# One slot earlier for the tree in VectorE's program

## The chip, the cores and the metric

The kernel runs on one core of a Trainium2 chip. The metric is the device time of one execution in microseconds. The core's engines work side by side and wait for each other through semaphores: TensorE (PE, with its weight loads shown apart as PEld), VectorE (DVE), ScalarE (ACT), GpSimd (POOL), and SyncE (SP), which issues the transfers.

## The reference

The input x is 32 batches of 256 tokens of 128 numbers, in float32. Each batch passes through attention and then through a soft decision tree, each with a norm before it, a norm behind it and a residual:

```
x = x + layernorm(attention(layernorm(x)))   # 16 heads of 8, causal softmax, output weights w_o
x = x + layernorm(tree(layernorm(x)))
tree(x): gate = sigmoid((x Wq^T) routers^T)           # 255 gates per token
         lp = product over 8 levels of gate or 1-gate # 256 leaf probabilities
         return (lp @ leaf_values) Wout_w^T + Wout_b
```

The part that matters here is `lp`: from 255 gates of a token, level by level (1, 2, 4 ... 128 nodes), the probabilities of its 256 leaves. Each level multiplies the level before by the gate and by one minus the gate.

## The kernel before

The work is a software pipeline written out by hand. A step has 12 slots, and each engine's program is a loop over steps and slots. One batch enters per step. Each piece of work has a time, counted in slots from the batch's start (the table of `T_` and `J_` names, lines 63 to 82); the piece stands in slot `time % 12`, and the batch that it then works on is `time // 12` steps old. So one step holds pieces of about eight batches, and 39 steps in all are run.

- **Scores.** Each batch has ten units of score matrices twice: once to find row maxima (`smax`, two PSUM banks in turn) and once for the exponentials (`sexp`, two banks). TensorE writes unit n of both; VectorE reduces `smax` into `mx` (lines 740 to 752), ScalarE exponentiates `sexp` into `probs` (line 612). The units 0 to 4 of the maxima stand in slots 4 to 8, the units 5 to 9 in slots 10, 11, 0, 1 and 2. TensorE begins unit n only when VectorE has done the maxima of unit n-2 (the semaphore `max_done`).
- **Single jobs.** Eleven small matrix jobs use three PSUM banks `misc` in turn, one per slot. Those named below: `J_Z` in slot 3 (the tree's gates; ScalarE then writes them as `u`, line 583), `J_O` in slot 4 (the attention output turned; VectorE takes reciprocals `rden`, line 718, and divides, `onorm`, line 780), `J_OT` in slot 6 (`onorm` turned, line 936), `J_XT` in slot 9 (`xn` turned, line 898) and `J_LPT` in slot 10, which turns the finished leaf probabilities (lines 965 and 966) and waits for the whole tree of the batch.
- **The tree.** `tree_level(b, k)` (line 668) makes level k on VectorE. Level 0 takes two small operations and waits for `u`; the levels 1 to 6 take two `scalar_tensor_tensor` operations each (lines 682 and 686); level 7 takes one, which writes `right`. Each level waits for the one before. `T_TREE + k // 2` is the time of level k, so two levels share a slot: the even one ahead of that slot's maxima, the odd one at the slot's end.
- **GpSimd** does the norms' `rstd` (line 402) with small helpers, and two residual sums of 128x256: `x` (line 428) and `outb` (line 442).
- **SyncE** sends the parts of queries and keys to DRAM and brings them back stacked for the scores, twelve transfers per batch (lines 360 and 363); TensorE's unit 0 waits for them.

Of the kernel before, what the change touches and what calls it, by code (L numbers as in the profile page):

```python
# [43 lines left out]
LEVELS = 8  # L44
# [32 lines left out]
T_LN2_STATS, T_LN2_NORM, T_X1 = 68, 70, 69  # L77
T_LN3_STATS = 71
J_X1T, J_Z = 72, 75
T_TREE = 77  # L80
J_LPT, J_RET = 82, 86
T_LN4_STATS, T_LN4_NORM, T_OUT, T_STORE = 86, 88, 88, 90

# [77 lines left out]
def sandwich_kernel(nc, x, w_qkv, w_o, Wq, routers, leaf_keys, leaf_values, Wout_w, Wout_b, out):  # L161
# [3 lines left out]
    with ExitStack() as ctx:  # L165
# [450 lines left out]
        def _(dve):  # L616
# [41 lines left out]
            def stats_of(k, b, src):  # L658
                for t in range(2):
                    nc.vector.bn_stats(stats[k][b.two][:, t, :], src[:, t, :]).then_inc(stats_done[k], 1)  # L660

            def aggregate(k, b):
                for t in range(2):
                    dve.wait_ge(stats_done[k], b.count(2, t + 1))
                    dve.nop(nofuse=True)
                    nc.vector.bn_aggr(mv[k][b.two][:, t, :], stats[k][b.two][:, t, :]).then_inc(mv_ready[k], 1)  # L666

            def tree_level(b, k):


                U, L, n = u[b.two], tree[b.two], 2**k
                if k == 0:
                    dve.wait_ge(u_ready, b.count(1, 1))
                    if b.has(2):
                        dve.wait_ge(lpT_ps, b.count(1, -1))
                    nc.vector.tensor_scalar(L[:, :, 2:3], U[:, :, 0:1], -1.0, 1.0, ALU.mult, ALU.add
                                            ).then_inc(tree_step, 1)
                    nc.vector.tensor_scalar(L[:, :, 3:4], U[:, :, 0:1], 1.0, None, ALU.add).then_inc(tree_step, 1)
                    return
                dve.wait_ge(tree_step, b.count(TREE, 2 * k))  # L680
                if k < LEVELS - 1:
                    nc.vector.scalar_tensor_tensor(  # L682
                        out=L[:, :, 2 * n:4 * n:2], in0=U[:, :, n - 1:2 * n - 1], scalar=1.0,
                        in1=L[:, :, n:2 * n], op0=ALU.subtract, op1=ALU.mult, reverse0=True).then_inc(tree_step, 1)
                dst = L[:, :, 2 * n + 1:4 * n:2] if k < LEVELS - 1 else right[b.two][:, :, :]
                nc.vector.scalar_tensor_tensor(  # L686
                    out=dst, in0=U[:, :, n - 1:2 * n - 1], scalar=1.0,
                    in1=L[:, :, n:2 * n], op0=ALU.add, op1=ALU.mult).then_inc(tree_step, 1)

            for st in steps():  # L690
                for slot in range(SLOTS):
# [30 lines left out]
                    if b:  # L722
                        dve.wait_ge(x1_ready, b.count(1, 1))
                        stats_of(2, b, x1[b.four])
                    for k in range(0, LEVELS, 2):
                        b = st.batch(slot, T_TREE + k // 2)
                        if b:
                            tree_level(b, k)
# [55 lines left out]
                    b = st.batch(slot, T_LN3_STATS)  # L784
                    if b:
                        aggregate(2, b)
                    for k in range(1, LEVELS, 2):
                        b = st.batch(slot, T_TREE + k // 2)
                        if b:
                            tree_level(b, k)  # L790
# [258 lines left out]
```

## Time and profile before

| | |
|---|---|
| median of 3 runs | 540.55 us (539.28 to 542.24) |
| the profiled execution | 539.7 us |
| its span, first to last instruction | 537.9 us |
| busy share of the span: TensorE, ScalarE, VectorE, GpSimd | 87%, 81%, 78%, 34% |
| TensorE's mean granted clock | 0.951 |
| steady step, from reciprocal to reciprocal | 302.91 to 317.68 us, 14.77 us |

The difference between the profiled execution's time and its span, 1.8 us, lies around the kernel. From about 82 us on a step repeats with the same period until about 465 us; before that the pipeline fills, behind it it drains. So one step in the middle, read closely, stands for most of the kernel. The timeline used below is that of the step around 302 to 317 us.

### The profile page before, as it was taken

The numbers are of one execution on the slowest core, as the hardware profiler recorded it, in microseconds if no ns is written. First come the engines' busy times: TensorE is split into PE (matmuls) and PEld (weight loads), VectorE is DVE, ScalarE is ACT, GpSimd is POOL, SyncE is SP. The second block draws the span as 40 slices with busy tenths as digits, with TensorE's granted clock in tenths as the row PEclk, the third lists the DMA queues.
The fourth block names the chain that finished last, engine by engine and source line by source line (L and its number), as shares of the span: only waits on it lengthen the run. The fifth ranks groups of instructions, "written<-read, shape, count | busy, mean of one in ns | idle before, by whom it ended". The sixth has DMA issues, their size and how long they took to land.

```text
span 537.9 us, 23649 instructions
## 1 busy us (share of the span) xinstructions
PE 468.9 (87%) x9075; PEld 326.4 (61%) x9075; DVE 417.4 (78%) x1468; ACT 436.1 (81%) x1226; POOL 180.9 (34%) x402
## 2 busy tenths in 40 slices
PE   3488888999999999999999999999999999989962
PEld 2355556666666666666666676666666666666641
DVE  2666778888898888888888988888888889877332
ACT  2324688889998888898899998988988999888852
POOL 7000022333333333333333333333333333223341
PEclk9656899999999999999999999999999999999975
DMA  2333333333333333333333333333333333220000
GB/s 78 98 99 101 113 99 96 99 101 104 100 100 102 101 112 111 97 99 101 101 104 100 98 102 102 111 113 101 94 102 103 103 96 94 89 73 14 13 10 20
DMA packets 59586, 49.11 MB, mean 91 GB/s; under 512 B 11090, under 2 KB 53330, under 8 KB 59474
## 3 DMA queue, kind: packets, MB, share of 16 engines
q1 hardware_dynamic: 58480, 47.14, 29.3%
q8 instruction: 72, 1.18, 0.9%
q10 hardware_dynamic: 994, 0.46, 0.3%
q14 instruction: 40, 0.33, 0.2%
HBM read 30.02 MB, written 16.78 MB: 87 GB/s over the span
## 4 chain that ended last, share of the span: by engine, by line
PE 51%; DVE 33%; issue 7%; ACT 3%; POOL 2%; SPq 2%; ACTq 1%; DMA 0%; POOLq 0%; DVEq 0%
PE misc L795 19%; PE smax L795 13%; PE pvps L795 7%; DVE mx L745 6%; DVE tree L686 5%; DVE mx L752 4%; DVE tree L682 4%; DVE mx L740 3%; PE sexp L795 3%; DVE mx L748 3%; PE misc L965 2%; PE misc L952 2%; PE misc L928 2%; DVE onorm L780 2%; DVE right L686 2%
## 5 line engine op out<-in xcount | busy, mean ns | idle before, releaser
L612 ACT ACTIVATE probs<-sexp 128x512 f32<-128x512 f32 x320 | 188.8, 594 | 3.7 <-PE sexp L795 3.0
L740 DVE TENSOR_REDUCE mx<-smax 128x2 f32<-128x512 f32 x128 | 87.8, 688 | 53.2 <-PE smax L795 53.0
L795 PE MATMUL smax<-kd,qs 48*64 48x256 bf16 (+3 forms) x2048 | 126.9, 235 | 0.0
L795 PE MATMUL sexp<-qs,kd 51*64 51x256 bf16 (+3 forms) x2048 | 123.7, 231 | 0.0
L795 PE MATMUL pvps<-probs,vaug 128*32 128x256 f32 (+3 forms) x2048 | 96.7, 307 | 0.0
L795 PE MATMUL smax<-mask,identb 64*64 64x256 bf16 (+1 forms) x640 | 89.3, 276 | 6.1 <-DMA qs<-spill 2.9
L402 POOL TENSOR_TENSOR rstd<-vare,neghalf 128x2 f32<-128x2 f32 x128 | 89.1, 696 | 10.0
L795 PEld LDWEIGHTS smax<-kd,qs 48*64 48x64 bf16 x2048 | 88.5, 110 | 0.5
L795 PE MATMUL sexp<-identb,mask 64*64 64x256 bf16 (+1 forms) x640 | 87.8, 271 | 0.0
L795 PEld LDWEIGHTS sexp<-qs,kd 51*64 51x64 bf16 x2048 | 86.3, 108 | 0.0
L745 DVE TENSOR_REDUCE mx<-smax 128x2 f32<-128x384 f32 x128 | 70.9, 554 | 11.4 <-PE smax L795 11.1
L795 PEld LDWEIGHTS smax<-mask,identb 64*64 64x64 bf16 x640 | 34.8, 105 | 52.0 <-issue 20.9
L795 PEld LDWEIGHTS pvps<-probs,vaug 128*32 128x32 f32 x2048 | 51.1, 109 | 23.1 <-issue 12.7
L399 POOL TENSOR_TENSOR vare<-msq,eps 128x2 f32<-128x2 f32 x64 | 12.8, 199 | 153.9 <-ACT square L483 153.9
L399 POOL TENSOR_TENSOR vare<-mv,eps 128x2 f32<-128x2 f32 x64 | 12.5, 195 | 148.5 <-DVE mv L666 148.5
L682 DVE SCALAR_TENSOR_TENSOR tree<-u,tree 128x4 f32<-128x4 f32 (+2 forms) x192 | 46.1, 240 | 3.7
L965 PE MATMUL misc<-ident,tree 128*128 128x128 f32 x64 | 17.0, 291 | 33.3 <-DVE right L686 33.3
L752 DVE TENSOR_REDUCE mx<-smax 128x4 f32<-128x512 f32 x64 | 43.9, 685 | 1.5 <-PE smax L795 1.5
L583 ACT ACTIVATE u<-misc,rstd 128x256 f32<-128x256 f32 x64 | 26.8, 470 | 19.4 <-PE misc L795 19.4
L795 PE MATMUL misc<-xT,wqk 128*128 128x256 f32 x128 | 39.8, 438 | 1.8 <-ACT xT L448 1.8
L686 DVE SCALAR_TENSOR_TENSOR tree<-u,tree 128x4 f32<-128x4 f32 (+2 forms) x192 | 38.8, 202 | 0.0
L483 ACT ACTIVATE square<-misc 128x128 f32<-128x128 f32 x128 | 33.6, 273 | 5.9 <-PE misc L795 5.8
(110 smaller groups left out, 1000.7 us busy)
## 6 DMA issues: line engine op xcount, KB each, us to landing
spill<-parts SPq DMA_DIRECT2D x32, 384.0 KB, 2.7
kd<-spill SPq DMA_DIRECT2D x64, 96.0 KB
qs<-spill SPq DMA_DIRECT2D x64, 96.0 KB
xin<-in_L_attn_x_dram SPq DMA_DIRECT2D x32, 128.0 KB, 2.6
kd<-spill SPq DMA_DIRECT2D x64, 64.0 KB
qs<-spill SPq DMA_DIRECT2D x64, 64.0 KB
out_dram<-outb SPq DMA_DIRECT2D x32, 128.0 KB, 1.9
kd<-spill SPq DMA_DIRECT2D x64, 32.0 KB
```

What stands on the lines that cost most here:

```text
L399: nc.gpsimd.tensor_tensor(vare[k][two][:, :], variance, eps[:, :], ALU.add).then_inc(step, 1)
L402: nc.gpsimd.tensor_tensor(rstd[k][two][:, :], vare[k][two][:, :], neghalf[:, :], ALU.pow).then_inc(step, 1)
L483: nc.scalar.activation(square[:, k // 2, b.two, t, :], src[:, 128 * t:128 * t + 128], ACT.Square, scale=float(D) ** -0.5, accum_out=msq[k] ...
L583: last = nc.scalar.activation(u[b.two][:, t, :], misc[slot % MISC_BANKS][:, GATES * t:GATES * t + GATES], ACT.Tanh, scale=rstd[2][b.two][: ...
L612: nc.scalar.activation(probs[b.two][:, n, :], sexp[n % 2][:, :], ACT.Exp, scale=float(DK) ** -0.5).then_inc(exp_done, 1)
L682: nc.vector.scalar_tensor_tensor(out=L[:, :, 2 * n:4 * n:2], in0=U[:, :, n - 1:2 * n - 1], scalar=1.0, in1=L[:, :, n:2 * n], op0=ALU.subtr ...
L686: nc.vector.scalar_tensor_tensor(out=dst, in0=U[:, :, n - 1:2 * n - 1], scalar=1.0, in1=L[:, :, n:2 * n], op0=ALU.add, op1=ALU.mult).then_ ...
L740: nc.vector.tensor_reduce(mx[b.two][:, first:first + 2, 3], S.rearrange("p (h t) -> p h t", h=2), AX_X, ALU.max).then_inc(max_done, 1)
L745: nc.vector.tensor_reduce(mx[b.two][:, first:first + 2, 2], S.rearrange("p (h t) -> p h t", h=2)[:, :, 0:192], AX_X, ALU.max)
L752: nc.vector.tensor_reduce(mx[b.two][:, first:first + 4, 1], S.rearrange("p (h t) -> p h t", h=4), AX_X, ALU.max).then_inc(max_done, 1)
L795: return nc.tensor.matmul(dst, lhsT, rhs, start=start, stop=stop, skip_group_check=True)
L965: nc.tensor.transpose(bank[:, 256 * t:256 * t + 128], tree[b.two][:, t, HALF:2 * HALF], ident[:, :])
```

## The change

`T_TREE` goes from 77 to 76, so the levels 0 and 1 move from slot 5 to slot 4, the levels 2 and 3 to slot 5, 4 and 5 to slot 6, 6 and 7 to slot 7. Level 7 also moves within its slot: it is no longer at the slot's end but right behind level 6, ahead of the maxima.

```diff
-T_TREE = 77
+T_TREE = 76
@@ VectorE's loop, ahead of the slot's maxima
-                    for k in range(0, LEVELS, 2):
+                    for k in (0, 2, 4, 6, 7):
                         b = st.batch(slot, T_TREE + k // 2)
                         if b:
                             tree_level(b, k)
@@ VectorE's loop, at the slot's end
-                    for k in range(1, LEVELS, 2):
+                    for k in (1, 3, 5):
                         b = st.batch(slot, T_TREE + k // 2)
                         if b:
                             tree_level(b, k)
```

Only VectorE's order changes; the other engines' programs are the same. The head of the tree in VectorE's program, in any step of the middle, before the change (`rden` is the reciprocal of slot 4, `mx` the maxima, the first two `tree` rows are level 0, the pairs of 682 and 686 one level each, with 2, 4, 8 ... nodes as the last size):

```order
L718 RECIPROCAL rden<-misc 128x32
L740 TENSOR_REDUCE mx<-smax 128x2
L780 TENSOR_TENSOR onorm<-misc,rden 128x256
L676 TENSOR_SCALAR tree<-u 128x2
L678 TENSOR_SCALAR tree<-u 128x2
L740 TENSOR_REDUCE mx<-smax 128x2
L682 SCALAR_TENSOR_TENSOR tree<-u,tree 128x2x2
L686 SCALAR_TENSOR_TENSOR tree<-u,tree 128x2x2
```

And the same place on VectorE after it:

```order
L718 RECIPROCAL rden<-misc 128x32
L676 TENSOR_SCALAR tree<-u 128x2
L678 TENSOR_SCALAR tree<-u 128x2
L740 TENSOR_REDUCE mx<-smax 128x2
L780 TENSOR_TENSOR onorm<-misc,rden 128x256
L682 SCALAR_TENSOR_TENSOR tree<-u,tree 128x2x2
L686 SCALAR_TENSOR_TENSOR tree<-u,tree 128x2x2
L682 SCALAR_TENSOR_TENSOR tree<-u,tree 128x2x4
```

Level 0 went ahead of the maxima of unit 0 and of the division, and the levels 1 and 2 ahead of the maxima of unit 1. The tree's tail on VectorE before the change, from the maxima of unit 3 (lines 745 and 748) to those of unit 5 (line 740):

```order
L745 TENSOR_REDUCE mx<-smax 128x2
L748 TENSOR_REDUCE mx<-smax 128x2
L682 SCALAR_TENSOR_TENSOR tree<-u,tree 128x2x32
L686 SCALAR_TENSOR_TENSOR tree<-u,tree 128x2x32
L682 SCALAR_TENSOR_TENSOR tree<-u,tree 128x2x64
L686 SCALAR_TENSOR_TENSOR tree<-u,tree 128x2x64
L752 TENSOR_REDUCE mx<-smax 128x4
L686 SCALAR_TENSOR_TENSOR right<-u,tree 128x256
L740 TENSOR_REDUCE mx<-smax 128x2
```

And after the change, from the levels 5 and 6 on:

```order
L682 SCALAR_TENSOR_TENSOR tree<-u,tree 128x2x32
L686 SCALAR_TENSOR_TENSOR tree<-u,tree 128x2x32
L682 SCALAR_TENSOR_TENSOR tree<-u,tree 128x2x64
L686 SCALAR_TENSOR_TENSOR tree<-u,tree 128x2x64
L686 SCALAR_TENSOR_TENSOR right<-u,tree 128x256
L745 TENSOR_REDUCE mx<-smax 128x2
L748 TENSOR_REDUCE mx<-smax 128x2
L752 TENSOR_REDUCE mx<-smax 128x4
```

The maxima of the units 3 and 4 stood ahead of the tree's last operation and now stand behind it.

## Rows read from the trace of the kernel before

**Rows 1.** The list of waits: engine, line, waited for, us in total, times, longest.

```profile
PE misc L965 <- DVE right L686: 33.3, 30, 4.3
```

**Rows 2.** Windows, one step: length, then each engine's busy time; clock, DMA.

```profile
302.91:317.68 14.77, 13.80 (x291) 9.61 (x283) 12.65 (x46) 13.40 (x39) 5.36 (x12) 1.00 0.33 102
```

**Rows 3.** Timeline of VectorE, 303 to 311 us: start, us, what, [idle before <-releaser].

```profile
303.16 0.69 DVE L740 TENSOR_REDUCE mx<-smax 128x2 f32<-128x512 f32 x1
303.77 0.41 DVE L780 TENSOR_TENSOR onorm<-misc,rden 128x256 f32<-128x256 f32 x1
304.10 0.16 DVE L676 TENSOR_SCALAR tree<-u 128x2 f32<-128x2 f32 x1
...
304.85 0.43 DVE L682 SCALAR_TENSOR_TENSOR tree<-u,tree 128x4 f32<-128x4 f32 x1
...
305.39 0.17 DVE L682 SCALAR_TENSOR_TENSOR tree<-u,tree 128x8 f32<-128x8 f32 x1
...
305.56 0.55 DVE L745 TENSOR_REDUCE mx<-smax 128x2 f32<-128x384 f32 x1
...
306.22 0.17 DVE L682 SCALAR_TENSOR_TENSOR tree<-u,tree 128x16 f32<-128x16 f32 x1
...
306.72 0.55 DVE L745 TENSOR_REDUCE mx<-smax 128x2 f32<-128x384 f32 x1
...
307.99 0.29 DVE L686 SCALAR_TENSOR_TENSOR tree<-u,tree 128x128 f32<-128x128 f32 x1
308.19 0.69 DVE L752 TENSOR_REDUCE mx<-smax 128x4 f32<-128x512 f32 x1
308.79 0.42 DVE L686 SCALAR_TENSOR_TENSOR right<-u,tree 128x256 f32<-128x256 f32 x1
310.49 0.69 DVE L740 TENSOR_REDUCE mx<-smax 128x2 f32<-128x512 f32 x1 [1.28 <-PE smax L795]
```

**Rows 4.** Timeline of TensorE in the same step.

```profile
304.37 0.44 PE L936 MATMUL misc<-ident,onorm 128*128 128x128 f32 x2
...
305.81 0.30 PE L795 MATMUL smax<-mask,identb 64*64 64x256 bf16 x2
...
306.92 0.30 PE L795 MATMUL smax<-mask,identb 64*64 64x256 bf16 x2
...
307.95 0.44 PE L898 MATMUL misc<-ident,xn 128*128 128x128 f32 x2
309.35 0.30 PE L965 MATMUL misc<-ident,tree 128*128 128x128 f32 x1 [0.97 <-DVE right L686]
```

**Rows 5.** Timeline of ScalarE in the same step.

```profile
302.26 0.84 ACT L583 ACTIVATE u<-misc,rstd 128x256 f32<-128x256 f32 x2 [0.60 <-PE misc L795]
```

**Rows 6.** Timeline of GpSimd in the same step.

```profile
303.35 0.69 POOL L402 TENSOR_TENSOR rstd<-vare,neghalf 128x2 f32<-128x2 f32 x1
304.11 0.20 POOL L406 TENSOR_TENSOR mr<-mv,rstd 128x2 f32<-128x2 f32 x1
...
304.54 0.73 POOL L442 TENSOR_TENSOR outb<-x,retn 128x256 f32<-128x256 f32 x1
...
309.94 0.72 POOL L428 TENSOR_TENSOR x<-xin,yn 128x256 f32<-128x256 f32 x1 [0.80 <-ACT yn L489]
```

**Rows 7.** Timeline of VectorE near the end, one operation of the tree.

```profile
493.84 0.73 DVE L686 SCALAR_TENSOR_TENSOR tree<-u,tree 128x4 f32<-128x4 f32 x1
```

**Rows 8.** Timeline of GpSimd at the same time.

```profile
493.82 0.73 POOL L442 TENSOR_TENSOR outb<-x,retn 128x256 f32<-128x256 f32 x1 [1.92 <-ACT retn L489]
```

**Rows 9.** Timeline of SyncE: the last stacked transfer of two batches, issue.

```profile
313.38 0.29 SPq L363 DMA_DIRECT2D qs<-spill  x1
...
476.47 0.29 SPq L363 DMA_DIRECT2D qs<-spill  x1
```

**Rows 10.** Timeline of TensorE: unit 0 of the same two batches.

```profile
317.35 0.24 PE L795 MATMUL smax<-mask,identb 64*64 64x128 bf16 x2
...
479.12 0.24 PE L795 MATMUL smax<-mask,identb 64*64 64x128 bf16 x2 [0.20 <-DMA qs<-spill]
```

## The prediction

> **What bounds the kernel now.** I read the list of waits first. TensorE is the busiest engine, and it has one wait of weight: its job that turns the leaf probabilities waits for the tree's last operation `right`, 30 times, 33.3 us in all [rows 1]. In the window of one steady step TensorE is busy 13.80 us of 14.77, ScalarE 13.40, VectorE 12.65, at a granted clock of 1.00 [rows 2]. So TensorE lacks about 1 us per step, and the timeline shows where: `xn` turned at 307.95 for 0.44, then nothing until 309.35, 0.97 us that `right` ends [rows 4]. VectorE's timeline is the other half: it works without a gap from the maxima of unit 0 at 303.16 to `right` at 308.79 plus 0.42, ends at 309.21, and then itself idles 1.28 us until TensorE has made unit 5 [rows 3]. The two engines wait for each other in turn once per step. 0.14 us pass from the end of `right` to the start of TensorE's job (309.21 to 309.35); I use this lag for every handover from VectorE to TensorE.
>
> The timeline shows this gap in 28 steps, in nearly all of them at 0.96 or 0.97: 28 x 0.97 = 27.2 us of the 33.3. The two others, the longest of 4.3 us among them, belong to the drain, where no maxima stand ahead of `right`.
>
> **What the change removes.** Two blocks of maxima stand ahead of `right` now and behind it afterwards: unit 3, which like unit 2 takes 306.22-305.56 = 0.66 us, and unit 4, 308.79-308.19 = 0.60 [rows 3]. That is 1.26 us off the path to `right`, more than the gap of 0.97, so TensorE itself is late next. No instruction is added and VectorE's sum is the same. The bound on the gain is therefore the gap: with 0.97 per step gone a step would last 13.80, which is also TensorE's busy time [rows 2]. The `xn` pair takes 0.44 together, though the first of the leaf job alone takes 0.30 [rows 4]: matmuls in a row overlap, so the job may start about 0.1 before the pair's end, and up to 1.05 may come back. That is the upper end.
>
> **What it adds: four handovers that become close.** I lay the new order over the old times of this step.
> - Level 0 begins where unit 0's maxima began, at 303.16. It needs `u`, which ends at 302.26+0.84 = 303.10 [rows 5]: just in time. Unit 0 takes 303.77-303.16 = 0.61, so the level-0 pair takes 304.85-0.61-304.10 = 0.14.
> - Unit 0 then runs 303.30 to 303.91 and `onorm` from 303.91 to 304.32. With the lag TensorE can turn it at 304.46; it does so at 304.37 now [rows 4]. Cost 0.1 us, on TensorE's path.
> - `onorm` passes VectorE on after 0.33 (304.10-303.77), so level 1 starts at 304.24 and level 2 at about 304.5, a quarter of a us later (the level-2 pair takes 305.56-305.39 = 0.17, and a level waits a little for the one before). GpSimd's `outb` starts at 304.54 and lasts until 305.27 [rows 6].
> - This is a collision that the trace shows today: level 1's first operation at 304.85 takes 0.43, to 305.28, just when `outb` ends, where level 2's takes 0.17 [rows 3, 6]. In the drain a level-1 operation, half the size of the one of 0.17, takes 0.73 beside `outb`: 493.84 to 494.57 against 493.82 to 494.55 [rows 3, 7, 8]. The tree's operations read two SBUF operands, and so does `outb`. The stall today is about 0.27; for the new place the bounds are 0 (level 2 done before `outb` starts) and 0.55 (blocked to its end). I take the upper one, since 304.5 is not ahead of 304.54 with its second operation. So level 2 ends with `outb`, at about 305.27.
> - Unit 1 then runs from 305.25 for 0.61 to 305.86, its result at 305.94. TensorE's unit 3 waits for it: 306.08 against 305.81, and 305.91 with the 0.1 above. TensorE is now 0.27 late.
> - The levels 3 and 4 take 306.72-306.22 = 0.50, unit 2 the 0.66: 307.02, its result at about 307.10. TensorE's unit 4 wants it at 306.92+0.27 = 307.19 and has it at 307.24: 0.32 late.
> - The levels 5 and 6 take 308.19-306.72-0.66 = 0.81, to 307.83. Level 7 must wait until level 6 has ended, 0.09 later than VectorE is free (307.99+0.29 against 308.19), so it runs from about 307.95 to 308.37. With the lag, 308.51. TensorE has `xn` done at 308.39+0.32 = 308.71 and can pass on at 308.6 to 308.7. `right` is no longer waited for.
> - Unit 3's maxima follow, done at about 309.04; unit 5 stands 0.56 behind TensorE's start of the leaf job, near 309.2. Level.
>
> So the job at 309.35 starts at about 308.6, and a step gains about 0.75 us; the bounds are 1.05 from above (no stall, no lag) and, below, what the rivals give.
>
> **A rule on the stall.** The Trainium skill, page "SBUF — State Buffer", section "SBUF: two separate sides", says that VectorE and GpSimd share one pair of ports, that the one that starts first holds it for its whole instruction, and that this hits VectorE's operations with two SBUF inputs or in a two-port mode. `outb` agrees. But the row of `mr` does not: it runs 304.11 to 304.31 on GpSimd while level 0 at 304.10 takes its plain 0.16 [rows 3, 6]. By the rule to the letter the long `rstd` at 303.35 would hold level 0 in its new place; that is the third rival below.
>
> **Other cover.** The queries and keys of the next batch are the next thing behind TensorE. Their last transfer is issued at 313.38 and unit 0 uses them at 317.35, 3.97 later; the batch whose unit 0 did wait had 479.12-476.47 = 2.65 [rows 9, 10]. So about 1.3 us of cover, and the step takes 0.75 of it: hidden in most steps. In the step of 479 the cover is gone already (a wait of 0.20), so that step gains nothing, and I set off 0.7 us in all for single transfers that land late, an estimate from the spread between these two batches. The sum `x` ends at 309.94+0.72 = 310.66 [rows 6]; VectorE's statistics of it will come to it earlier and wait some tenths, which its idle time of 1.28 covers. ScalarE with 13.40 us per step still fits into 14.0. The drain and the filling keep their order of latencies; I count 0.
>
> **Sum.** 27 steps x 0.75 = 20.25, less 0.7: 19.5 us. Against the profiled execution 539.7-19.5 = 520.2; it ran 0.85 below the median of the runs, against which it would be 521.0. I forecast 520.5.
>
> **Rivals.**
> 1. No stall by `outb`: level 2 is through before it, or `outb` waits instead. Then only the 0.1 of `onorm` is left, a step gains about 0.95, 27 x 0.95 = 25.7, less 1.5 for transfers as the cover shrinks: 515.5. For it: `outb` follows VectorE's own statistics, so the two race within 0.05 us. Against: in the drain GpSimd won such a race.
> 2. More of the close handovers slip, each by 0.1 to 0.2, or the transfers land late often. A step gains 0.3 to 0.6: 524 to 532. For it: four handovers lie within 0.1 us of need.
> 3. Level 0 meets `rstd`, 303.35 to 304.04, and is held: 0.88 later than I have it. `onorm` could be turned at 304.46+0.88 = 305.34, TensorE waits 0.97 there, and what the gap gave is gone: a step gains 0.1 at most, 28 x 0.08 = 2.2, 537.5. Against: the row of `mr`, and level 0 begins 0.19 ahead of `rstd`.
> 4. Slower: `u` comes late. Level 0 stands ahead of unit 0's maxima and of `onorm`, so whatever `u` is late by, TensorE's turn of `onorm` is late by, and with it every unit behind. The price is us for us, and from 0.75 us on the change loses; with 1.2 us a step loses 0.45, 28 x 0.45 = 12.6: 552. For it: ScalarE is busy 13.40 us and gets less time for it. Against: `u` waits 0.60 us for TensorE today [rows 5], so it follows TensorE, and that wait must be used up first.
> 5. The gap stays: something else than `right` held the job at 309.35. The lag of 0.14 speaks against it; 540.
>
> **How the numbers follow.** Forecast (517 to 524) 0.50; rival 1 0.22; rival 2 0.14; rival 3 0.05; rival 4 0.04; rival 5 0.05. About 0.5% (2.7 us) is what a measurement here can tell from no change. Faster by more: the first three and part of 5, 0.90; within: 0.06; slower: 0.04. The range runs from 513, the bound of 1.05 per step less the transfers, to 529, which takes in half of rival 2.
>
> **What would show it.** Right: the wait of TensorE's line 965 for `right` all but gone from the list, a steady step of 13.9 to 14.1 us, a level-2 operation of 0.5 to 0.7 us that ends with `outb`, VectorE's idle time ahead of unit 5 down from 1.28 to a few tenths, and new waits of its statistics for `x`. With no long level-2 operation and a step of 13.7 to 13.85 it is rival 1. Waits of TensorE for `onorm` near 1 us would be rivals 3 or 4, told apart by whether `u` or `rstd` ends ahead of level 0. Waits of unit 0 for transfers in many steps would make the forecast too low.

## The result and the profile after

| | before | after |
|---|---|---|
| median of 4 runs each | 539.91 us (538.53 to 542.24) | 515.63 us (515.0 to 516.86) |
| the profiled execution, its span | 539.7, 537.9 | 515.97, 514.2 |

The ratio is 0.9549, 95% interval 0.9509 to 0.9589: 24 us or 4.5% faster. The forecast was 520.5, in a range of 513 to 529. Of all runs in this document one, at 518.38 us in the last experiment, was a slow one, more than 1.5% above the fastest of its kernel, and is left out there.

Three rows of the list of waits of the kernel after (engine, line, waited for; us in total, times, longest):

```profile
DVE stats L660 <- POOL x L428: 23.8, 32, 2.9
...
PE smax L795 <- DMA qs<-spill: 8.8, 11, 3.5
...
PE misc L965 <- DVE right L686: 5.6, 2, 4.3
```

TensorE's wait for `right` went from 30 times and 33.3 us [rows 1] to two times, both in the drain. In its place VectorE's statistics wait for `x`, and TensorE's unit 0 waits for the queries in 11 cases (4 of them in the filling, the 3.5 among them; before, 3 cases in all). Such queries are called late below.

One undisturbed step after, by the windows view (columns as in [rows 2]):

```profile
288.06:301.74 13.68, 13.68 (x291) 9.63 (x283) 12.38 (x47) 12.99 (x39) 5.41 (x12) 1.00 0.38 109
```

14.77 us became 13.68 at the same granted clock of 1.00, and TensorE's row is busy in all of it. VectorE's timeline in this step, to be laid beside [rows 3]:

```profile
286.82 0.19 DVE L768 TENSOR_TENSOR mrest<-mx,mparts 128x32 f32<-128x32 f32 x1
...
287.27 0.19 DVE L773 TENSOR_TENSOR mparts<-mrest,mparts 128x32 bf16<-128x32 f32 x1
...
288.30 0.15 DVE L676 TENSOR_SCALAR tree<-u 128x2 f32<-128x2 f32 x1
...
289.62 0.17 DVE L682 SCALAR_TENSOR_TENSOR tree<-u,tree 128x8 f32<-128x8 f32 x1
289.70 0.16 DVE L686 SCALAR_TENSOR_TENSOR tree<-u,tree 128x8 f32<-128x8 f32 x1
...
292.46 0.42 DVE L686 SCALAR_TENSOR_TENSOR right<-u,tree 128x256 f32<-128x256 f32 x1
292.80 0.55 DVE L745 TENSOR_REDUCE mx<-smax 128x2 f32<-128x384 f32 x1
...
294.52 0.69 DVE L740 TENSOR_REDUCE mx<-smax 128x2 f32<-128x512 f32 x1 [0.36 <-PE smax L795]
...
295.86 0.49 DVE L660 BATCH_NORM_STATS2 stats<-x 128x6 f32<-128x128 f32 x2 [0.65 <-POOL x L428]
```

GpSimd (compare [rows 6]), ScalarE ([rows 5]) and TensorE ([rows 4]) in the same step:

```profile
286.40 0.69 POOL L402 TENSOR_TENSOR rstd<-vare,neghalf 128x2 f32<-128x2 f32 x1
...
289.69 0.77 POOL L442 TENSOR_TENSOR outb<-x,retn 128x256 f32<-128x256 f32 x1
```

```profile
287.40 0.84 ACT L583 ACTIVATE u<-misc,rstd 128x256 f32<-128x256 f32 x2 [0.59 <-PE misc L795]
```

```profile
289.58 0.41 PE L936 MATMUL misc<-ident,onorm 128*128 128x128 f32 x2
...
293.14 0.44 PE L898 MATMUL misc<-ident,xn 128*128 128x128 f32 x2
293.41 0.27 PE L965 MATMUL misc<-ident,tree 128*128 128x128 f32 x1
```

Counted from the start of `u` (302.26 before, 287.40 after), `right` ends at 5.48 instead of 6.95 us and the leaf job starts at 6.01 instead of 7.09: 1.08 earlier, overlapping the end of the `xn` pair. The maxima of unit 3 (292.80) stand behind it, and it is ready 0.53 us before its reader, of which the handover takes about 0.14. Here level 2 takes its plain 0.17 and 0.16.

**Where the 24 us are.** The leaf job of an early and of a late step, 27 steps apart, before:

```profile
87.92 0.30 PE L965 MATMUL misc<-ident,tree 128*128 128x128 f32 x1 [0.79 <-DVE right L686]
...
485.72 0.30 PE L965 MATMUL misc<-ident,tree 128*128 128x128 f32 x1 [1.16 <-DVE right L686]
```

and after:

```profile
86.03 0.27 PE L965 MATMUL misc<-ident,tree 128*128 128x128 f32 x1
...
461.08 0.33 PE L965 MATMUL misc<-ident,tree 128*128 128x128 f32 x1
```

The 27 steps took 397.80 us and take 375.05: 22.75 less, a mean of 13.89 after. The filling gave 1.89, the drain took 0.94; in sum 23.7, the difference of the spans. At 13.68 the 27 would take 369.4, so 5.7 us went into steps longer than that (up to 14.63). They show two disturbances. In eight of them an operation of level 2 is held: it meets `outb` and lasts until that ends. One such step, VectorE and GpSimd:

```profile
109.78 0.66 DVE L682 SCALAR_TENSOR_TENSOR tree<-u,tree 128x8 f32<-128x8 f32 x1
```

```profile
109.69 0.72 POOL L442 TENSOR_TENSOR outb<-x,retn 128x256 f32<-128x256 f32 x1
```

The operation ends where `outb` ends (110.44 and 110.41). In seven of the 27, unit 0 waits for its queries, and the whole step shifts. One case, on TensorE with the leaf jobs of the steps around it, and the transfer behind which these queries stood, in SyncE's timeline:

```profile
169.16 0.30 PE L965 MATMUL misc<-ident,tree 128*128 128x128 f32 x1
...
177.91 0.24 PE L795 MATMUL smax<-mask,identb 64*64 64x128 bf16 x2 [0.56 <-DMA qs<-spill]
...
183.55 0.27 PE L965 MATMUL misc<-ident,tree 128*128 128x128 f32 x1
...
197.31 0.27 PE L965 MATMUL misc<-ident,tree 128*128 128x128 f32 x1
```

```profile
172.95 1.75 SPq L360 DMA_DIRECT2D kd<-spill  x1
...
175.41 0.30 SPq L363 DMA_DIRECT2D qs<-spill  x1
...
297.35 0.47 SPq L360 DMA_DIRECT2D kd<-spill  x1
```

The issue of one part of the keys took 1.75 us where that of the same part takes 0.47 in the step at 297. So the last transfer left 1.3 us later than it would have behind an issue of 0.47, and unit 0 waits 0.56. The other late cases are not all of this kind. In the step of 315 no issue is long, and the last transfer itself came in late; SyncE and TensorE:

```profile
312.21 0.29 SPq L363 DMA_DIRECT2D qs<-spill  x1
```

```profile
315.63 0.24 PE L795 MATMUL smax<-mask,identb 64*64 64x128 bf16 x2 [0.47 <-DMA qs<-spill]
```

From issue to use that is 3.42 us, where 175.41 to 177.91 is 2.50.

The two disturbances are linked. A late unit 0 pushes the maxima of unit 0 back, and the tree's head with them, onto `outb`: six of the seven late steps have a held operation of level 1 or 2 as well. Five steps are held without a late query.

### The profile page after: what moved, and what is told of

Same layout as the page of the kernel before. It is cut to its first block, busy times and chain, and to the rows that moved or that the text cites. A ratio compares the mean times of both kernels' runs of the same rounds, so it can differ in the third digit from the quotient of the medians.

```text
span 514.2 us, 23649 instructions
## 1 busy us (share of the span) xinstructions
PE 466.1 (91%) x9075; PEld 326.2 (63%) x9075; DVE 417.5 (81%) x1468; ACT 428.3 (83%) x1226; POOL 182.7 (36%) x402
## 4 chain that ended last, share of the span: by engine, by line
PE 57%; SPq 14%; DVE 7%; issue 7%; ACT 6%; DMA 5%; POOL 3%; ACTq 1%; POOLq 0%; DVEq 0%
PE misc L795 20%; PE smax L795 14%; PE pvps L795 10%; SPq L360 6%; SPq L363 6%; DMA qs<-spill 5%; PE sexp L795 4%; PE misc L936 2%; PE misc L898 2%; SPq L347 1%; PE misc L952 1%; POOL rstd L402 1%; PE misc L928 1%; PE misc L965 1%; ACT probs L612 1%
## 5 line engine op out<-in xcount | busy, mean ns | idle before, releaser
L682 DVE SCALAR_TENSOR_TENSOR tree<-u,tree 128x4 f32<-128x4 f32 (+2 forms) x192 | 42.9, 223 | 3.6
L686 DVE SCALAR_TENSOR_TENSOR tree<-u,tree 128x4 f32<-128x4 f32 (+2 forms) x192 | 40.4, 211 | 0.0
L795 PE MATMUL misc<-xT,wqk 128*128 128x256 f32 x128 | 38.4, 426 | 2.0 <-ACT xT L448 2.0
L500 ACT ACTIVATE xn<-xin,nmr,rstd 128x128 f32<-128x128 f32 x64 | 28.1, 494 | 12.3 <-POOL nmr L409 12.3
```

Source lines behind the costliest of these rows:

```text
L500: nc.scalar.activation(xn[b.two][:, t, :], xin[b.eight][:, t, :], ACT.Identity, bias=nmr[b.two][:, t:t + 1], scale=rstd[0][b.two][:, t:t + ...
L682: nc.vector.scalar_tensor_tensor(out=L[:, :, 2 * n:4 * n:2], in0=U[:, :, n - 1:2 * n - 1], scalar=1.0, in1=L[:, :, n:2 * n], op0=ALU.subtr ...
L686: nc.vector.scalar_tensor_tensor(out=dst, in0=U[:, :, n - 1:2 * n - 1], scalar=1.0, in1=L[:, :, n:2 * n], op0=ALU.add, op1=ALU.mult).then_ ...
L795: return nc.tensor.matmul(dst, lhsT, rhs, start=start, stop=stop, skip_group_check=True)
```

## The experiments

The theory: one part alone does half, since each alone takes one block of maxima, that of unit 4, off the path to `right`, and only both together take off that of unit 3 too; the 13.68 us are TensorE's own; what is left over them is the stall by `outb` and the late queries. The rivals: only the earlier slot counts; level 2's stall follows from late queries; another handover holds the step. The edits shown are against the kernel after, save the first two, which are against the one before; every ratio is to the kernel before, run beside it (539.77 for the first four experiments, 540.10 for the others).

**The slot alone.**

```diff
-T_TREE = 77
+T_TREE = 76
```

> The tree starts at slot 76, but the last level stays at the end of its slot, behind the maxima of unit 3. Theory (every block of maxima that stands ahead of `right` costs its own time until TensorE's busy time bounds the step): unit 3 is back on the path, `right` ends about 0.6 us later than in the changed kernel's undisturbed steps (5.48 us after the start of `u`, so 6.1), TensorE's leaf job starts at 6.24 instead of 6.01, a step of 13.9 us, 519 to 522 us in all. Rival (only the tree's early start counts, the place of the last level is neutral): 515.6 us and TensorE does not wait for `right`.

Measured: 527.47 us (524.33 to 531.51, four runs), ratio 0.9772 (0.9716 to 0.9829). The waits, and leaf jobs on TensorE, the second of them that of the only steady step in which neither level 1 nor level 2 is held:

```profile
PE misc L965 <- DVE right L686: 15.6, 27, 4.3
```

```profile
129.77 0.30 PE L965 MATMUL misc<-ident,tree 128*128 128x128 f32 x1 [0.41 <-DVE right L686]
...
143.60 0.30 PE L965 MATMUL misc<-ident,tree 128*128 128x128 f32 x1
...
302.43 0.30 PE L965 MATMUL misc<-ident,tree 128*128 128x128 f32 x1 [0.42 <-DVE right L686]
```

TensorE still waits for `right`, 0.42 in nearly every step, but these are steps in which `outb` holds level 2 (0.73), so the wait alone does not show what the last level's place is worth. The third experiment has the same hold in its steady steps with the last level moved: 13.98 there against 14.40 here, neither with late queries, so the place is worth 0.42 beside a hold. The one step without a hold lasted 13.83 (143.60-129.77), 0.15 over the undisturbed 13.68, and its leaf job stood 6.16 behind the start of `u`, where the theory had 6.24. So the last level's place matters, and the rival that it does not is gone, though for the undisturbed step by a single one. The time was missed because the hold was not expected.

**The last level alone.**

```diff
-for k in range(0, LEVELS, 2):
+for k in (0, 2, 4, 6, 7):
...
-for k in range(1, LEVELS, 2):
+for k in (1, 3, 5):
```

> The tree starts at slot 77 as before, but its last level stands ahead of the maxima of unit 4. Theory: 0.60 us of maxima off the path, about 0.1 of it lost because the last level must wait for the one before, so 0.5 per step in 28 steps: 14 us, 526 us, and TensorE still waits for `right` about 0.45 us in each step. Rival (only the early start counts): 540 us.

Measured: 526.61 us (524.63 to 526.96), ratio 0.9745 (0.9715 to 0.9774). Waits, VectorE, TensorE:

```profile
PE misc L965 <- DVE right L686: 19.9, 30, 4.3
```

```profile
300.92 0.42 DVE L686 SCALAR_TENSOR_TENSOR right<-u,tree 128x256 f32<-128x256 f32 x1
301.26 0.69 DVE L752 TENSOR_REDUCE mx<-smax 128x4 f32<-128x512 f32 x1
```

```profile
301.49 0.30 PE L965 MATMUL misc<-ident,tree 128*128 128x128 f32 x1 [0.50 <-DVE right L686]
```

The gap of 0.97 is down to about 0.49, and a step lasts 14.28: with unit 4's maxima (0.60) behind `right` about half comes back, as the theory had it.

**The store of the output behind the stacked transfers**, which gives these a head start.

```diff
-T_LN4_STATS, T_LN4_NORM, T_OUT, T_STORE = 86, 88, 88, 90
+T_LN4_STATS, T_LN4_NORM, T_OUT, T_STORE = 86, 88, 88, 94
```

> The changed kernel with the output's store four slots later (94), so that SyncE issues it behind the twelve stacked transfers. Theory (the steps longer than 13.68 us begin with queries that land late, and the stall beside `outb` follows from that): the stacked transfers are issued 0.5 us earlier, waits of TensorE for them nearly vanish from the steady steps, nearly all steps are 13.7 us, 510 to 513 us. Rival (the stall beside `outb` is a race of its own, whatever the transfers do): 515 to 516 us, with as many second-level operations over 0.5 us as now, about 10.

Measured: 517.05 us (516.32 to 518.38), ratio 0.9578 (0.9551 to 0.9605): no gain over the kernel after. The waits, one step by windows, then VectorE and GpSimd:

```profile
PE smax L795 <- DMA qs<-spill: 4.5, 4, 2.3
```

```profile
290.06:304.04 13.98, 13.97 (x287) 9.72 (x283) 13.05 (x47) 13.15 (x39) 5.36 (x12) 1.00 0.37 108
```

```profile
291.57 0.17 DVE L682 SCALAR_TENSOR_TENSOR tree<-u,tree 128x8 f32<-128x8 f32 x1
291.66 0.73 DVE L686 SCALAR_TENSOR_TENSOR tree<-u,tree 128x8 f32<-128x8 f32 x1
```

```profile
291.64 0.73 POOL L442 TENSOR_TENSOR outb<-x,retn 128x256 f32<-128x256 f32 x1
```

Late queries became rare, from 11 cases to 4, three of them in the filling, and yet the steady steps last 13.98, with level 2 held in each. So level 2 can lose without any late query, and the theory's hope for a gain fell. This kernel is the forecast's regime in pure form: 14.77-13.98 = 0.79 per step. It also shows that a full TensorE row does not prove a bound by TensorE: 13.97 of 13.98 here, though 0.30 of the step can be taken away.

**The loads of x ahead of the stacked transfers**, the opposite push.

```diff
-T_LOAD = -9
+T_LOAD = -5
```

> The changed kernel with the input's load moved from slot 3 to slot 7, so that SyncE issues it ahead of the stacked transfers, which start some 0.45 us later. Theory (late queries): the undisturbed steps have 0.2 to 0.5 us of cover, so most steps now wait for queries, then meet `outb`: 13.9 to 14.2 us a step, 519 to 525 us. Rival (the transfers do not matter): 515 to 516 us.

Measured: 522.94 us (521.75 to 524.96), ratio 0.9686 (0.9646 to 0.9725). The waits:

```profile
PE smax L795 <- DMA qs<-spill: 14.1, 20, 2.5
```

Twenty late queries, and 7.3 us lost against the kernel after. Eighteen of them fall into the 27 steps, where there were seven. But operations of level 1 or 2 that last over 0.4 us rose with them, from 11 to 19 of the 27 steps, so the 7.3 us are the price of both.

**`outb` out of the tree's slots, and the store behind the stacked transfers.**

```diff
-T_LN4_STATS, T_LN4_NORM, T_OUT, T_STORE = 86, 88, 88, 90
+T_LN4_STATS, T_LN4_NORM, T_OUT, T_STORE = 86, 88, 92, 94
```

> The changed kernel with the sum `outb` four slots later (92), behind the `rstd` of slot 8 in GpSimd's program, where VectorE only reduces maxima, and its store at 94, behind the stacked transfers. Theory (two things lengthen a step beyond 13.68 us: `outb` holding a tree operation, and queries that land late): both go, no level-2 operation over 0.2 us, every steady step 13.65 to 13.75 us, about 27 x 0.2 = 5.5 us under the changed kernel: 509 to 511 us. Rival (something else makes the long steps): 514 to 516 us.

Measured: 510.88 us (509.66 to 515.85, six runs), ratio 0.9472 (0.9434 to 0.951) to the kernel before: 4.7 us under the kernel after, and the lowest median of all. The two were not run side by side; the intervals of their ratios to the kernel before just touch (0.9509 to 0.9589 for the kernel after). One step by windows, and its level 2:

```profile
275.95:289.63 13.68, 13.68 (x291) 9.63 (x283) 12.38 (x47) 12.99 (x39) 5.37 (x12) 1.00 0.37 108
```

```profile
277.49 0.17 DVE L682 SCALAR_TENSOR_TENSOR tree<-u,tree 128x8 f32<-128x8 f32 x1
277.58 0.16 DVE L686 SCALAR_TENSOR_TENSOR tree<-u,tree 128x8 f32<-128x8 f32 x1
```

Level 2 is never held, and the steady steps last 13.68 save three with late queries. (The profiled execution is the longest of the six.) VectorE's busy time fell by 13.05-12.38 = 0.67 against the kernel with the store alone moved, about the 0.57 of one held operation.

**`outb` out of the way, the store still ahead of the stacked transfers**, those of the next step.

```diff
-T_LN4_STATS, T_LN4_NORM, T_OUT, T_STORE = 86, 88, 88, 90
+T_LN4_STATS, T_LN4_NORM, T_OUT, T_STORE = 86, 88, 92, 102
```

> As the one before, but the store stays ahead of the stacked transfers, those of the next step (time 102). It leaves the transfers as late as in the changed kernel and takes only `outb` out of the tree's way. Theory: late queries alone cost a step what they are late by, with nothing added behind: steps of 13.68 us, with some of 13.7 to 14.3, about half of the 5.5 us comes back: 511 to 514 us. If late queries are nothing without the stall: as the one before, 509 to 511.

Measured: 517.15 us (512.79 to 519.4), ratio 0.9568 (0.9513 to 0.9622). Waits, and a step with late queries on TensorE:

```profile
PE smax L795 <- DMA qs<-spill: 11.4, 14, 3.7
```

```profile
308.39 0.27 PE L965 MATMUL misc<-ident,tree 128*128 128x128 f32 x1
...
316.98 0.24 PE L795 MATMUL smax<-mask,identb 64*64 64x128 bf16 x2 [0.51 <-DMA qs<-spill]
...
322.62 0.27 PE L965 MATMUL misc<-ident,tree 128*128 128x128 f32 x1
...
336.26 0.27 PE L965 MATMUL misc<-ident,tree 128*128 128x128 f32 x1
```

No operation of level 2 is held, and still nothing is gained: the step of 316 lasts 14.23 (322.62-308.39), the next one 13.64 (336.26-322.62). With the two kernels above this makes a square: store moved alone 517.05, `outb` moved alone 517.15, neither 515.63, both 510.88. By the totals either disturbance alone seems to cost as much as both. The traces do not bear that out, because the number of disturbed steps changes from corner to corner. Of the 27 steps of each profiled execution these are disturbed:

| | held at level 1 or 2 (over 0.4 us) | late queries, their waits in sum |
|---|---|---|
| neither moved | 11 | 7, 4.0 us |
| store alone | 25 | 1, 0.6 us |
| `outb` alone | 0 | 10, 6.4 us |

Step by step the two nearly add up, each counted with the step behind it. A late query alone, 0.51 at 316, makes the two steps 14.23+13.64-2x13.68 = 0.51 longer. A hold alone costs 0.30 per step where all are held (13.98-13.68). Both together, 0.56 late at 177 in the kernel after with level 1 held (0.57), cost 28.15-2x13.68 = 0.79 from 169.16 to 197.31: the 0.56 and 0.23 for the hold. So each corner with one disturbance gone had more of the other. Why `outb` moved alone had more late queries is open; the counts are of one execution each. The time was missed, since the number of late queries was set too low.

**Level 0 back behind the division**, on top of the fastest version.

```diff
-T_LN4_STATS, T_LN4_NORM, T_OUT, T_STORE = 86, 88, 88, 90
+T_LN4_STATS, T_LN4_NORM, T_OUT, T_STORE = 86, 88, 92, 94
...
-for k in (0, 2, 4, 6, 7):
+for k in (2, 4, 6, 7):
...
-for k in (1, 3, 5):
+for k in (0, 1, 3, 5):
```

> The kernel with `outb` at 92 and the store at 94, and level 0 back behind the maxima of unit 0 and the division, just ahead of level 1. Theory (level 0 in front delays `onorm` by its 0.14, and TensorE waits about 0.07 us for it in each step): TensorE turns `onorm` at 2.11 us after the start of `u` instead of 2.18, a step lasts 13.6 us, about 27 x 0.07 = 2 us under the kernel with level 0 in front. Rival (level 0 and 1 back to back wait for one another and the tree ends later, into TensorE's path): the same or up to 2 us slower.

Measured: 512.45 us (510.64 to 514.1, five runs), ratio 0.9483 (0.945 to 0.9517): no gain over the kernel with both moved. One step:

```profile
275.07:288.76 13.69, 13.65 (x291) 9.63 (x283) 12.53 (x47) 13.00 (x39) 5.38 (x12) 1.00 0.38 109
```

`onorm` is turned 2.11 us behind the start of `u`, as early as before the change, and the step is the same. So the later `onorm` is not what holds 13.68. Which loop of waits does, apart from TensorE's own work of 13.65 to 13.68, stays open.

## Why the prediction was right, and what was mis-sized

- **The bound and the gap: right.** The wait for `right` was worth a step's 0.97 and is gone. The upper bound of 1.05 per step was reached: 1.08 in an undisturbed step, 22.75/27 = 0.84 in the mean.
- **That both moves are needed: right.** Each alone gives 12.3 and 13.2 us and leaves a wait of 0.42 to 0.50 in nearly every step (the slot alone only beside the hold); together they give 24.
- **The handover of `onorm`: right in place, without effect in size.** Its turn moved from 2.11 to 2.18 us behind the start of `u`, 0.07 where 0.1 was counted; the last experiment shows that it costs the step nothing.
- **The stall by `outb`: the step that was mis-sized.** The working laid the new order over the old times, had level 2 at about 304.5 beside `outb` at 304.54, and took the upper bound for every step: 0.75 per step. The collision exists, and where it is met in all steps they gain 0.79 (13.98). But in the kernel after it is a race, lost in 8 of the 27 steps at level 2, and in three more, where queries were late, at level 1. The two forms of level 2 show the sum of it in the whole run:

```profile
L682 DVE SCALAR_TENSOR_TENSOR tree<-u,tree 128x8 f32<-128x8 f32 x32 | 8.2, 257 | 1.1
...
L686 DVE SCALAR_TENSOR_TENSOR tree<-u,tree 128x8 f32<-128x8 f32 x32 | 7.9, 247 | 0.0
```

 Against 0.17 and 0.16 undisturbed, 32 of each come to 5.6 us more, the stalls of the drain among them. Bounds that lie 0.3 us apart in the step, decided by some hundredths of a us, should have been carried as a mixture, not as one end. The time came out at the first rival's 515.5 by luck: its mechanism (no stall, 0.95 per step) is not what happened; undisturbed steps gain 1.08, the others less.
- **The late queries: too small.** 0.7 us was set off. In the 27 steps the seven waits come to 4.0 us; the last, 1.61 in the step that ends at 461.08, made that step only 0.95 longer (14.63). If the others cost their whole wait, as the one at 316 did with `outb` moved alone, late queries make about 3.3 of the 5.7 us, and some 2.4 are left for the held operations. The cover of 1.3 us took the 2.65 us of one batch for the time a transfer needs; in the kernel after, late ones took 2.21 to 3.42 from issue to use, and a single issue took up to 1.75.
- **Filling and drain: counted as 0**, and they gave 1.9 and took 0.9. The filling's later steps hold the same wait (0.79 at 87.92), so it gains too. The drain's 0.9 was not followed further.
- **The signs.** VectorE's idle time ahead of unit 5 fell from 1.28 to 0.36, and the new waits for `x` came, 23.8 us in 32, beside the path. The step of 13.9 to 14.1 was right for the disturbed steps alone.
- **The rivals.** Level 0 was not held: it takes 0.15, and is done as `rstd` begins, so the third rival's collision was hardly met. `u` was not late: it waits 0.59 for TensorE as before (0.60). Of the second rival, transfers that land late were there in part.

On the rule on the shared ports the trace splits. `outb`, 128x256, held an operation of 0.17 us until it ended, the row at 109.78 above and the steady steps of the third experiment. `rstd` at 286.40, 0.69 us long but 128x2 in size, did not: VectorE's `mrest`, which reads `mx` and `mparts` from SBUF, ran inside it at 286.82 in 0.19, as long as the operation of the same size at 287.27, which starts after `rstd` has ended. The Trainium skill, page "SBUF — State Buffer", section "SBUF: two separate sides", has the first to start hold the pair for its whole instruction, for VectorE's operations with two SBUF inputs against a GpSimd operation that reads SBUF. The large operation agrees with that, the small one does not, and the measurement decides: by that rule `mrest` would have ended no earlier than `rstd`, at 287.09, where it ended at 287.01. Whether it is the size or the kind of the small operation that matters was not tested. The working's own evidence against the rule, the row of `mr`, is no test of it: level 0 reads one SBUF operand, `u`, and began 0.01 ahead of `mr` (304.10, 304.11). Nor would that rule, to the letter, hold level 0 beside `rstd` as the third rival had it, since level 0 would have begun 0.19 ahead.

## What to carry to other kernels

Where two engines wait for each other in turn once per step, take off the path what need not stand ahead of the handover, and work out the gain from the gap, not from the work that was moved. Then look at what now starts within 0.1 us of something on another engine: if it is a race, price it as a mixture of won and lost steps, and move the other side out of that slot. Where two disturbances may be linked, test them in a square of four kernels, and count in each trace how often either occurs before comparing the totals: taking one away can make the other more frequent.

## What was not expected of the hardware

- One or two hundredths of a us decide the race. In the won step at 289 `outb` starts 0.07 behind level 2's first operation and 0.01 ahead of its second; in the lost step of the third experiment 0.07 behind and 0.02 ahead. The loser pays unequally: lost by VectorE, an operation of 0.17 takes 0.58 to 0.74; won by VectorE, `outb` takes 0.77 instead of 0.73.
- The kernel with more cover for its queries lost the race in nearly all steady steps (13.98 each), the one with less lost it at level 2 in 8 of 27, three of these behind a late query. Why the steps lock into one or the other was not settled.
- The issue of one DMA on SyncE's queue can take 1.75 us where it takes 0.47 in another step. Why was not found.
